# A causal convolution of six tiles computed with the channels on the partitions, in a hybrid layer on eight cores

### What is the reference?

```python
h = rms(layernorm(x)) * g_in
z, x, B, C, dt_raw = split(h @ W_in.T)          # x: 256 channels
x = silu(causal_depthwise_conv(x, conv_w, 4 taps) + conv_b)
dt = softplus(mean over a head's channels of (dt_raw @ W_dt.T + b_dt)); logA = -exp(A_log) * dt
# chunks of 64 tokens: intra = (C B^T * M) x ;  state = sum of decay * B x^T ;  inter = decay * C state
y = (intra + inter + x * D) * silu(z);  out = residual + rms(y) * g_out @ W_out.T
```

### What does the change do?

The convolution of tiles 8, 9, 10, 12, 13 and 14 is made in four units of three tiles by 128 channels. TensorE projects such a unit once, with the channels on the partitions; ScalarE makes the first tap and the bias, VectorE adds the three other taps with per-partition scalars, ScalarE applies SiLU, TensorE transposes back, and VectorE multiplies the decay straight from PSUM. The untransposed weights for this are one more input, loaded last but for the biases. The ten other tiles are convolved as before; tiles 11 and 15 form a pair, and the own tiles 2 and 3 come last. Step sizes of tiles 8 to 15 stand ahead of the units. The skip term (x times D) is put on the mask's diagonal instead of being added later. Constants and the remainders of the B and C weights move from VectorE to GpSimd. Several buffers become views of others.

```diff
-PAIRS = [(4, 5), (6, 7), (0, 1), (8, 9), (2, 3), (12, 13), (10, 11), (14, 15)]
+PAIRS = [(4, 5), (6, 7), (0, 1), (11, 15)]
+UNITS = [(k, g) for g in (2, 3) for k in range(2)]
+UB = 3
...
 # TensorE
+            def unit(n):
+                k, g = UNITS[n]
+                at = CH + (g - 1) * P - 1
+                pe.wait_ge(hT_ready, g)
+                if n < 3:
+                    pe.wait_ge(xb_ready, n + 1)
+                else:
+                    pe.wait_ge(u_done, n - 2)
+                pe.wait_ge(wxu_made, 1)
+                product(unit_bank(n), lambda a: WxU[:, a, k * P:(k + 1) * P],
+                        lambda a: hT[:, a, 0:UB, at:at + TAPS + P]).then_inc(u_psum, 1)
+
+            def turned_unit(n):
+                k, g = UNITS[n]
+                pe.wait_ge(acc_ready, g - 1)
...
+                for b in range(UB):
+                    ins = turned(turned_bank[n][:, b * P:(b + 1) * P], acc(g)[:, k, b, :])
+                ins.then_inc(r_psum, 1)
...
-            conv_tile(2, 0)
+            conv(2, 0)
             turn(3)
-            conv_tile(2, 1, group=2)
+            conv(2, 1)
+            for i in range(8, 16):
+                step_size(i)
+            unit(0)
+            unit(1)
...
-            pe.wait_ge(xb_ready, 1)
-            conv_tile(3, 0, group=3)
+            unit(2)
...
-            project(wB, wB_made, BT_psum, M_exp)
-            conv_tile(3, 1)
+            project(wB, 0, M_exp)
...
-            project(wC, wC_made, CT_psum, BT_ready)
-            conv(4)
-            gather(0)
-            gather(1)
-            conv(5)
-            gather(2)
+            unit(3)
+            project(wC, 1, bc_ready)
+            pe.wait_ge(u_done, 2)
+            conv(3, 0, biased=True)
+            pe.wait_ge(xs_ready, 1)
+            gather(PAIRS[0])
+            pe.wait_ge(xs_ready, 2)
+            gather(PAIRS[1])
+            pe.wait_ge(xs_ready, 3)
+            gather(PAIRS[2])
+            conv(3, 1, biased=True)
+            pe.wait_ge(u_done, 3)
+            turned_unit(0)
+            turned_unit(1)
...
-            gather(3)
-            gather(5)
-            conv(6)
-
-            pe.wait_ge(W_ready, 1)
+            pe.wait_ge(r_done, 2)
+            gather(range(8, 8 + UB))
+            pe.wait_ge(weighed, 1)
...
+            turned_unit(2)
+            turned_unit(3)
+            pe.wait_ge(heads_own, 1)
+            pe.wait_ge(taps_beside, 2)
+            conv_tile(OWN_T, own_bank[0][:, 0:DI], biased=True).then_inc(x_psum, 1)
+            pe.wait_ge(xs_ready, 4)
+            pe.wait_ge(r_done, 4)
+            gather((*range(12, 12 + UB), *PAIRS[3]), last=True)
+            conv_tile(OWN_T + 1, own_bank[1][:, 0:DI], biased=True).then_inc(x_psum, 1)
...
             state(0)
-            conv_tile(LAST, 0)
-            gather(6)
-            pe.wait_ge(xb_ready, LAST)
-            conv_tile(LAST, 1)
             own_sums(0)
-            gather(7)
+            state(1)
             inter(0)
-            state(1)
             own_sums(1)
...
 # VectorE
+            def unit_taps(n):
+                k, g = UNITS[n]
+                for tap in range(1, TAPS):
+                    at = COLS["taps"][0] + tap * KI + k
+                    if tap == 1:
+                        dve.wait_ge(u_first, n + 1)
+                    ins = dve.scalar_tensor_tensor(acc(g)[:, k, :, :], unit_bank(n)[:, :, 1 + tap:1 + tap + P], cols[:, at:at + 1],
+                                                   acc(g)[:, k, :, :], ALU.mult, ALU.add)
+                    if tap < PAD:
+                        link(ins)
+                ins.then_inc(u_done, 1)
...
+            biased(2)
             steps_in(WHOLE, (dt_psum, NG - 1), dt_z)
...
+            unit_taps(0)
             log_rates(WHOLE, dt_ln, la_ready)
...
-            biased(2)
-            biased(3)
+            unit_taps(1)
+            unit_taps(2)
+            unit_taps(3)
...
             weighted(0)
             weighted(1)
+            weighted(2)
+            weighted_unit(0)
+            weighted(3)
+            weighted_unit(1)
+            weigh(0)
+            weigh(1)
+            weighted_unit(2)
+            weighted_unit(3)
...
-                link(dve.tensor_tensor(base[:, t, :], intra_bank[t][:, 0:DI], xD[:, t, :], ALU.add))
...
 # ScalarE
+            act.wait_ge(res_ready, 1)
+            beside(own_tiles, half_tiles(PAD)[:, :, NB:, :], range(PAD), taps_beside)
+            first_tap(0)
+            softplus(WHOLE, dt_z, dt_ln)
+            first_tap(1)
...
             for g in range(2):
                 act.wait_ge(diff_psum, g + 1)
                 act.activation(M[:, g, :, :].rearrange("p a l -> p (a l)"), pT[g][:, :], ACT.Exp).then_inc(M_exp, 1)
 
-            copy(wC[:, HI, :], wzbc[:, WC:WC + H * DS], wC_hi)
-            softplus(WHOLE, dt_z, dt_ln)
+            copy(wC[:, HI, :], wzbc[:, WC:WC + H * DS], wBC_hi)
+            first_tap(2)
...
 # GpSimd
+            pool.wait_ge(wBC_hi, 1)
+            pool.tensor_tensor(wB[:, LO, :], wzbc[:, WB:WB + H * DS], wB[:, HI, :].bitcast(F32),
+                               ALU.subtract).then_inc(wBC_made, 1)
+            pool.wait_ge(res_ready, 1)
...
+            masked(0)
+            pool.wait_ge(wBC_hi, 2)
+            pool.tensor_tensor(wC[:, LO, :], wzbc[:, WC:WC + H * DS], wC[:, HI, :].bitcast(F32),
+                               ALU.subtract).then_inc(wBC_made, 1)
+            masked(1)
```

More of the change, by code:

```diff
@@ L52, in _spans @@
     return at
-NCOL = _spans(COLS, (("gin", 1), ("gout", KI), ("bdt", KI), ("wdt", KI * H), ("gub", 2 * E), ("rwT", E), ("qkb", 2), ("taps", KI * TAPS)))
+NCOL = _spans(COLS, (("gin", 1), ("gout", KI), ("bdt", KI), ("wdt", KI * H), ("gub", 2 * E), ("rwT", E), ("qkb", 2), ("taps", KI * TAPS), ("cvb", KI)))
 NROW = _spans(ROWS, (("alog", H), ("dskip", H), ("lsc", AH), ("hsc", AH)))
 NBIAS = _spans(BIAS, (("conv", DI), ("q", DM), ("k", DM), ("v", DM), ("att", DM), ("rb", E)))
-OWN_PAIR = 4
-PAIRS = [(4, 5), (6, 7), (0, 1), (8, 9), (2, 3), (12, 13), (10, 11), (14, 15)]
-PREFIX_PAIRS = [p for p in PAIRS if p[0] != OWN_T]
+PAIRS = [(4, 5), (6, 7), (0, 1), (11, 15)]
+STRIDE = [1, 1, 1, 4]
+UNITS = [(k, g) for g in (2, 3) for k in range(2)]
+UB = 3
 NQ = E // 2
@@ L69, with hybrid_layer @@
 GLU_CAP = GLU_ALPHA * GLU_LIMIT / (1.0 + math.exp(-GLU_ALPHA * GLU_LIMIT))
-LAST = len(PAIRS) - 1
 LATE = 5 * 16
-def hybrid_layer(nc, x_win, cols_d, rows_d, bias_d, wx_d, wdt_d, wzbc_d, wo_d, att_d, gu_d, dn_d, db_d, out):
+SIDE = 3 * 16
+def hybrid_layer(nc, x_win, cols_d, rows_d, bias_d, wx_d, wxt_d, wdt_d, wzbc_d, wo_d, att_d, gu_d, dn_d, db_d, out):
     with ExitStack() as ctx:
@@ L173, in hybrid_layer @@
         sz = sb("sz", [P, NOWN, DI])
-        xD = sb("xD", [P, NOWN, DI])
+        t1 = sb("t1", [P, NOWN, DI])
+        WxU = sb("WxU", [P, 2, DI], F32R)
+        hO = sb("hO", [P, 2, TAPS, TOK], F32R)
+        eye = sb("eye", [P, CH])
         e2 = sb("e2", [P, NOWN, DI])
@@ L220, in hybrid_layer, with acc, unit_bank @@
         hP = wgu[:, :, :, :].rearrange("p a (t e) f -> p a t (e f)", t=TAPS)
-        base, base2, yi = (x[:, 4 * g:4 * g + 4, :].rearrange("p (t k) c -> p t (k c)", t=NOWN) for g in (1, 2, 3))
+        wx, wxT = y[:, 0, :].rearrange("p (k c) -> p k c", k=KI), y[:, 1, :]
+        bias = Zs[0:1, :, :, :].rearrange("p k b c -> p (k b c)")[:, 0:NBIAS]
+        sel_r = hT[0:2 * E, HI, :, :].rearrange("p b l -> p (b l)")[:, 0:E * P].rearrange("p (e l) -> p e l", e=E)
+        yi = xs[:, OWN_T:OWN_T + NOWN, :]
+        eyeD = Sb[:, :, :, :, :].rearrange("p k b g d -> p (k b g d)").rearrange("p (g t k l) -> p g t k l", g=2, t=NOWN, k=NPAIR)
+        def acc(g):
+            return xc[:, 4 * g:4 * g + UB, :].rearrange("p b c -> p (b c)").rearrange("p (k b l) -> p k b l", k=KI, b=UB)
+        def unit_bank(n):
+            return pX[n % 3][:, 0:UB * (TAPS + P)].rearrange("p (b l) -> p b l", b=UB)
         wC = A2[:, :, :, :, :, :].rearrange("p a g t k l -> p a (g t k l)")[:, :, 0:H * DS]
@@ L266, in tokens @@
         def tokens(a, i, tap):
+            if i < OWN_T:
+                return hP[:, a, tap, i * P:(i + 1) * P]
             if i < 4:
-                return hP[:, a, tap, i * P:(i + 1) * P]
+                return hO[:, a, tap, (i - OWN_T) * P:(i - OWN_T + 1) * P]
             j, b = divmod(i - 4, NB)
@@ L278, in half_tiles, with own_tiles, pair @@
             return hP[:, :, tap, :].rearrange("p a (r l) -> p a r l", l=CH)
-        def conv_bank(n):
-            return pX[n % 3]
-        last_bank = [pX[1], pX[0]]
+        def own_tiles(tap):
+            return hO[:, :, tap, :].rearrange("p a (r l) -> p a r l", l=CH)
+        def pair(tile, n):
+            a, z = PAIRS[n]
+            return tile[:, a:z + 1:STRIDE[n], :]
+        conv_bank = [pX[0], pX[1], pX[2], pX[1]]
+        own_bank = [pX[0], pX[1]]
+        turned_bank = [pX[2], pX[0], pX[1], pX[2]]
         intra_bank = [pT[1], pX[1]]
@@ L380, in _ @@
```

(171 more changed lines are left out.)

157 lines of the change are left out of this document (63 added, 94 removed).

### What does the profiler show before the change?

The page is one execution under the profiler, slowest core; times in us unless marked ns, Lnnn a source line. Parts: engine busy times, 40 slices in busy tenths (PEclk is TensorE's granted clock), DMA queues, the critical chain, the costliest instruction groups (busy, mean ns, idle before and its releaser), DMA issues. The chain is left out here.

```text
span 124.5 us, 2400 instructions; the slowest of 8 cores (120.4 to 124.5 us)
## 1 busy us (share of the span) xinstructions
PE 111.3 (89%) x918; PEld 102.5 (82%) x918; DVE 74.9 (60%) x225; ACT 53.2 (43%) x122; POOL 34.8 (28%) x60
## 2 busy tenths in 40 slices
PE   0069899998999999999998889999999999799992
PEld 0059799996999998998875779889899998799991
DVE  0149289769392927525577748796455835465972
ACT  0441769642458932227144429670261001159500
POOL 6353034794920040003811500120303121101100
PEclk9999999999999999999999999999997569999999
DMA  2788991000000000000000000000000000000001
GB/s 56 106 243 211 315 311 51 0 0 0 3 5 0 0 0 5 0 0 0 5 0 3 0 5 0 0 0 3 5 0 0 0 0 0 0 5 0 0 0 42
DMA packets 2221, 4.28 MB, mean 34 GB/s; under 512 B 521, under 2 KB 1185, under 8 KB 2082
## 3 DMA queue, kind: packets, MB, share of 16 engines
q1 hardware_dynamic: 1616, 3.77, 11.1%
q10 hardware_dynamic: 594, 0.36, 1.2%
HBM read 4.00 MB, written 0.13 MB: 33 GB/s over the span
## 5 line engine op out<-in xcount | busy, mean ns | idle before, releaser
L1190 PE MATMUL stateEven<-WxT 128*128 128x256 f32 x88 | 14.8, 330 | 0.0
L1190 PEld LDWEIGHTS stateEven<-WxT 128*128 128x128 f32 x88 | 13.5, 233 | 0.1
L1112 PE MATMUL convA<-WxT,hT 128*128 128x256 f32 x84 | 12.5, 292 | 0.0
L345 POOL TENSOR_TENSOR lr<-lv,minus_half 128x1 f32<-128x1 f32 (+1 forms) x10 | 7.5, 750 | 16.5 <-DVE lv L921 10.7
L1112 PEld LDWEIGHTS convA<-WxT,hT 128*128 128x128 f32 x84 | 10.9, 189 | 0.2
L443 POOL TENSOR_SCALAR xc<-xc 128x512 f32<-128x512 f32 x4 | 2.6, 661 | 20.0 <-ACT xc L643 20.0
L714 DVE BATCH_NORM_STATS2 bst<-x 128x6 f32<-128x128 f32 x16 | 3.5, 280 | 7.3 <-DMA x<-in_x 7.3
L569 ACT ACTIVATE xc<-xc 128x512 f32<-128x512 f32 x7 | 4.2, 624 | 5.6 <-DVE xc L766 5.6
L994 DVE SCALAR_TENSOR_TENSOR xc<-xc,xs 128x512 f32<-128x512 f32 (+1 forms) x10 | 5.7, 585 | 1.2 <-DVE xs L982 0.5
L854 DVE TENSOR_TENSOR xs<-xc,dec 128x512 f32<-128x512 f32 x6 | 4.0, 686 | 3.9 <-ACT xc L569 3.9
L1198 PE MATMUL small<-headmean,cols 128*8 128x4 f32 x4 | 0.2, 166 | 6.0 <-DMA cols<-in_cols 6.0
(11 more groups left out here) (315 smaller groups left out, 295.5 us busy)
## 6 DMA issues: line engine op xcount, KB each, us to landing
x<-in_x SPq DMA_DIRECT2D x4, 256.0 KB, 8.0
gu_raw<-in_gu SPq DMA_DIRECT2D x1, 1024.0 KB, 13.2
wzbc<-in_wzbc SPq DMA_DIRECT2D x1, 640.0 KB, 10.5
wdn<-in_dn SPq DMA_DIRECT2D x1, 512.0 KB
attw<-in_att SPq DMA_DIRECT2D x1, 256.0 KB
wx<-in_wx ACTq DMA_DIRECT2D x1, 128.0 KB, 8.0
conv_bias<-in_bias ACTq DMA_DIRECT2D x1, 128.0 KB, 9.9
WoT<-in_wo SPq DMA_DIRECT2D x1, 128.0 KB
```

The lines of the kernel that those rows point to most:

```text
L345: pool.tensor_tensor(dst, src, minus_half[:, 0:n], ALU.pow).then_inc(done[1], 1)
L1112: ins = pe.matmul(dst, left(a), right(b), start=start and n == 0, stop=stop and n == 2, skip_group_check=shared_bank)
L1190: pe.matmul(pZ[0][:, 0:rows.shape[1]], weights, rows, start=True, stop=True)
```

### What were the times without the change?

| | |
|---|---|
| median of 3 runs | 125.85 us (125.36 to 126.14) |
| the profiled execution, its time | 126.3 us |
| its span on the slowest core | 124.5 us (cores: 120.4 to 124.5) |
| TensorE busy | 111.3 us, 89% |
| VectorE, ScalarE, GpSimd busy | 74.9, 53.2, 34.8 us |
| TensorE's granted clock, 0 to 72 us | 1.00 |

### What was expected?

TensorE's instruction stream was taken to bound 24 to 50 us. Removing 9.5 us and adding 3, 1.5 and 0.5 left 4.5 us saved; 2 to 3 us of new idle time left 2, giving 123.7 us (121.0 to 126.2).

### What happened to the run time?

Slower: a run takes 2.9% more time than it did.

The change made the kernel slower: 129.23 us (128.96 to 129.70, 4 runs) against 125.67 us (125.36 to 126.14, 4 runs) beside it, a ratio of 1.029 with a 95% interval of 1.023 to 1.035. The ratios here leave out slow runs, in which the cores of one die together ran longer at a lower clock (one of the four), while the medians are of all runs.

A forecast was written before the change was run, and what follows sets the result against it.

The forecast's parts named there:

- The saved TensorE work: Before the state products: 9.5 us of tap products removed, 3, 1.5 and 0.5 us added, 4.5 us less TensorE work.
- The new waits: Between 32 and 45 us: new chains on other engines add 2 to 3 us of TensorE idle time.
- the exponentials: Masks' exponentials follow softplus and two first taps on ScalarE, and the B projection waits for them; no separate size given.
- 6.8 us for the taps: Twelve VectorE passes over 384 elements, about 0.57 us each, ahead of the tiles' first weighting; moved work gives back about as much.
- GpSimd's added work: GpSimd makes the B and C weight remainders, at 1.16 us for 512 elements; both projections wait for them.
- What follows the first residual is unchanged, and its time should stay: Everything behind the first residual: the change leaves it alone, so its time was expected to stay the same.
- The other side: Waits for exponentials, C weights and last unit's taps add up, over 5.5 us, about 127 us; slower by over 1%: 0.14.

### Why was the prediction wrong?

The forecast was 123.7 us (121.0 to 126.2), 2 us faster; measured were 129.23 us, 3.6 us slower than the kernel beside it. Below, the block is the stretch from a core's first convolution matmul to its last output projection of the state space block, and the rest is what TensorE does behind it. The block took 52.9 us on the median core before and 55.2 after, the rest 50.6 and 52.0.

**The main cause.** TensorE waited for the decay rates and their sums (1.07 and 1.69 us), because the five small VectorE instructions that make them, moved behind a unit's taps, now ran beside GpSimd's masks, C weight remainder and diagonals and took 4.05 us in place of 1.06. Behind these and a third wait of 0.93 us the granted clock fell from 2.4 to 1.2 GHz on all eight cores, for 3 to 7 us, and it fell again between 68 and 84 us on six of eight. Making the rates ahead of the taps, with nothing else changed, took the block from 55.2 to 50.5 us on the median core, and the kernel to 125.34 us.

**The saved TensorE work: right.** The prediction gave 9.5 us for the removed tap products and 3, 1.5 and 0.5 us for the new projections, transposes and bias rows, 4.5 us net. Three projections follow each other every 0.56 to 0.64 us, about 2.4 us for twelve; three transposes take about 0.4 us, 1.6 for twelve; two bias rows take 0.6. That is 4.9 us net by the parts. TensorE's busy time in the whole block, at the full clock, says 4.3 us: first the kernel before, core 0, then the changed one with the rates ahead of the taps, core 6. After its stretch and its length each line gives TensorE's busy time:

```profile
16.91:69.84 52.93, 50.91 (x502) 46.80 (x500) 34.72 (x97) 27.29 (x58) 18.92 (x22) 1.00 0.03 10
16.90:67.38 50.48, 46.55 (x456) 42.01 (x454) 35.06 (x94) 29.04 (x61) 26.83 (x39) 1.00 0.03 9
```

Idle time goes from 2.0 to 3.9 us, mainly by new waits for the masks' exponentials (0.97 us) and for the weighted tiles (1.3 us). So with the rates first the block is 2.4 us shorter than in the kernel before.

**The new waits: the step that failed.** The prediction said "I expect 2 to 3 us of new TensorE idle time between 32 and 45 us". The three gaps in the trace are 3.7 us, all before 37 us, and over the block TensorE is idle for 5.3 us where it was for 2.0, at a clock that falls besides. The 2 us of new idle time that the rates-first order leaves would have fitted the forecast; what it lacked is the 3.0 us for the rates. It named the right place for one wait, the exponentials (0.93 us), and counted 6.8 us for the taps (measured 7.4 us, 616 ns each in place of the 570 estimated). It did not count the wait for the rates at all, although the diff puts a unit's taps ahead of them. And it took GpSimd's added work only as something to wait for, not as something that stretches VectorE's instructions; no TensorE wait in the block ended on a weight remainder. The kernel before showed the stretching already (its core 0, VectorE and then GpSimd):

```profile
27.29 1.88 DVE L821 COPY after_half<-after 64x128 f32<-64x128 f32 x1
33.88 1.70 DVE L838 TENSOR_TENSOR A<-wzbc,A 128x512 fp32r<-128x512 f32 x1
23.68 4.52 POOL L395 TENSOR_TENSOR A<-laR,tri 128x512 fp32r<-128x512 f32 x4 [0.64 <-DVE laR L813]
28.14 0.94 POOL L400 MEMSET Sb<- 128x1024 f32 x1
32.49 2.54 POOL L417 TENSOR_TENSOR M<-M,tri 128x512 f32<-128x512 f32 x2
```

A copy of 64 by 128 constants took 1.88 us and ended 0.1 us after GpSimd's row, where one of 64 by 64 took 0.19 us with GpSimd idle; a remainder of 512 elements took 1.70 us beside the masks, where the other took 0.84. With GpSimd's C remainder, second mask and diagonals held back until the rates were made, and nothing else changed, the kernel took 126.56 us, and the way to the end of the decay sums was 3.2 us shorter.

**The clock: left out.** The sum took each microsecond of idle time as a microsecond. With dummy matmuls in the three early gaps, and what ends each gap unchanged, the clock stayed at 2.4 GHz there, the kernel took 128.16 us, and the block 53.54 us in place of 55.18: 1.6 us for the early drop. The Trainium skill ("TensorE: Matmul & The Clock Gate", What's actually happening) says that the gate passes either half or all of the pulses; the trace agrees: its rows of 4 us show 1.00, 0.50 or, where the clock changes within a row, a value between.

**"What follows the first residual is unchanged, and its time should stay": wrong.** The instructions did stay, but they ran at the lower clock for some microseconds on most cores, 52.0 us on the median core in place of 50.6, and 54.5 on the slowest core. With dummies only in the short gaps at the end of the block, each core took 50.5 to 50.8 us, and the kernel 127.45. This drop does not hang on the early one: it came on three cores with the rates first and on seven with GpSimd held back, where the clock had not fallen before. The gaps themselves are nearly those of before (on core 3 the waits are 0.5, 0.3 and 0.8 us, against 0.2, 0.1, 0.2 and 0.8 before); new is also that the small products of the own tokens stand together ahead of them, with no convolution between. Which of the two makes the clock fall was not separated.

**The other side.** The strongest way to a slower kernel was told as waits that add up to over 5.5 us and 127 us. Waits and the clock did so together: in the block, 3.0 us for the rates (53.5 to 50.5), 1.6 us for the early clock and 2 us of other new waits, less 4.3 us of saved work, come to 2.3 us more; measured are 2.2. Behind the block the median core lost 1.4 us and the slowest 3.9.

With both mends, the rates first and the late dummies, the kernel takes 123.06 us, 1.9% under the kernel before (interval 0.9% to 2.8%). How much the dummies alone would give the kernel before was not run. The block by itself, at 50.5 us with the rates first and no dummies added, shows that the change can save 2.4 us there; the order of work around it, and the clock behind that, undid it.

### What carries over to other kernels?

When an instruction moves to GpSimd, look at what VectorE does in the same microseconds: small SBUF-to-SBUF steps on a critical chain can each take as long as the GpSimd instruction that runs beside them. Put the short chain that TensorE waits for ahead of the long passes, not behind them. And price an idle gap of a busy TensorE twice, as the gap itself and as the matmuls behind it, which may run at half the clock; a few dummies in the gap tell the two apart.

### What did the runs show of the hardware?

VectorE's stretched instructions last to the end of a GpSimd instruction: a 32-element copy took 0.18 us alone and 1.12 us beside a 1.28 us GpSimd product, while the taps, which read one operand from PSUM, took 1.92 us for three wholly beside GpSimd's mask and remainder (with the rates made first), and 1.91 us for three with GpSimd idle.

The kernel before sits close to the edge of the clock itself: in its profiled execution one of eight cores (core 4; the slowest, core 7, kept 1.00 there) fell to 0.57 at 68 to 72 us, and three had a drop at 92 to 104 us. The slowest core is often one with such a drop. What follows the block took 50.5 to 50.6 us where the clock held until the last few us, and 50.7 to 54.5 us where it fell there: 0.2 us more for a drop from 96 us alone (core 2 of the kernel before), 4 us more where it lay at half from 71 to 81 us (core 0 of the changed kernel). How much of a drop lies over dummy matmuls, which nothing waits for, may decide its cost; that was not separated from its place and length.
